# Routing spread over three attentions, and the second sequence's rotary parts from the plain product alone

## The edit

The routing is done later. Choosing the first expert moves from ahead of the first attention into its step 1, the second choice to steps 2 to 6; the count and the offsets move into the second attention, the slots, the gates and the experts of the tiles into the third. The second sequence is projected and turned like the later ones: no swapped product, two products of 64 partitions, and a sum, which for the two query parts stays on GpSimd. `PACE` goes from 11 to 15, so the loads of weights start one sequence later. Each transfer of a burst of rows now waits only for the transfer of the same place in the burst before. The diff is whole.

```diff
--- before.py
+++ after.py
@@ -53,7 +53,7 @@
 
 SCAT_BURST = 4
 
-PACE = 11
+PACE = 15
 
 LOOP_ROUNDS = 8
 LOOP_END = LOOP_ROUNDS * WBUFS
@@ -435,14 +435,6 @@
 
             return 1 if b == NSEQ - 2 else 5
 
-        def plain_bank(b, part):
-
-            return B[0] if b == 1 else B[part % 2]
-
-        def swapped_bank(b, part):
-
-            return B[1] if b == 1 else B[2 + part % 2]
-
         def half_cols(half):
 
             return slice(half * SEQ // 2, (half + 1) * SEQ // 2)
@@ -595,7 +587,7 @@
             def second_turned_half(part):
 
                 pool.wait_ge(proj_free, 4 + part + 1)
-                pool.tensor_tensor(QT[1][part], RT[0][0], RT[0][1], ALU.subtract).then_inc(qk_done, 1)
+                pool.tensor_tensor(QT[1][part], RT[0][0], RT[0][1], ALU.add).then_inc(qk_done, 1)
 
             def slots(k):
 
@@ -619,6 +611,7 @@
             pool.tensor_copy(BFC[:].rearrange("p a b -> p (a b)"), CST[:, 0:3 * P]).then_inc(prep, 1)
             for part in range(2):
                 turned_half(part)
+            second_turned_half(0)
             pool.wait_ge(lg_out, 1)
             pool.wait_ge(r_top, 2)
             pool.tensor_tensor(DIF, TOP[:, 1, :], TOP[:, 0, :], ALU.subtract).then_inc(r_sh, 1)
@@ -627,11 +620,10 @@
             pool.tensor_scalar(WST[:], W3[:, 3, :], SCL[:, 0:1], 0.5, ALU.mult, ALU.mult).then_inc(w_ready, 1)
             pool.tensor_scalar(HB[:], VEC[:, V_BDEC:V_BGATE + 1], 0.5, None, ALU.mult).then_inc(w_ready, 1)
 
-            second_turned_half(0)
+            second_turned_half(1)
             pool.wait_ge(r_cnt_out, 1)
             pool.wait_ge(r_scan, 1)
             pool.tensor_tensor(POS0, LOWER, EXB[:, :, 0:NT].rearrange("p e n -> p n e"), ALU.add).then_inc(r_pos, 1)
-            second_turned_half(1)
             pool.wait_ge(r_pos, 1)
             pool.wait_ge(r_carry, 1)
             pool.tensor_tensor(by_sequence(POS1), by_sequence(POS0), of_sequence(carried(CARRY)), ALU.add).then_inc(r_pos, 1)
@@ -652,10 +644,7 @@
 
                 for i in range(SCAT_BURST):
                     n = group * SCAT_BURST + i
-                    if burst and i == 0:
-                        for j in range(SCAT_BURST - 1):
-                            pool.wait_ge(scat[j], 16 * burst)
-                    if burst and i == SCAT_BURST - 1:
+                    if burst:
                         pool.wait_ge(scat[i], 16 * burst)
                     pool.indirect_dma_start(
                         out=slots_x, out_offset=bass.IndirectOffsetOnAxis(ap=SLOT[:, k, n:n + 1], axis=0),
@@ -848,17 +837,17 @@
 
                 if part == 0 and b == 0:
                     pe.wait_ge(ld_wqk, 16 * 2)
-                free = 4 * b + (part if b == 1 else {0: 0, 1: 0, 2: 1, 3: 2}[part])
+                free = 4 * b + {0: 0, 1: 0, 2: 1, 3: 2}[part]
                 if free > 0:
                     pe.wait_ge(proj_free, free)
-                if b == 1 and part == 1:
+                if b == 2 and part == 1:
                     pe.wait_ge(r_cnt_out, 1)
                 if part == 3 and b == 0:
                     pe.wait_ge(cvo_done, 1)
                 if part < 3:
-                    mm = pe.matmul(plain_bank(b, part)[:], WQK[:, part, :], xt, start=True, stop=True)
-                    if b < 2:
-                        mm = pe.matmul(swapped_bank(b, part)[:], WQS[:, part, :], xt, start=True, stop=True)
+                    mm = pe.matmul(B[part % 2][:], WQK[:, part, :], xt, start=True, stop=True)
+                    if b == 0:
+                        mm = pe.matmul(B[2 + part % 2][:], WQS[:, part, :], xt, start=True, stop=True)
                 else:
                     for i in (2, 3, 0, 1):
                         if i == 0:
@@ -911,7 +900,7 @@
                         pe.wait_ge(o_done, c)
                 else:
                     pe.wait_ge(o0_done, TPS * b + COMBINE_AFTER[k] + 1)
-                if b == 1 and k == 4:
+                if b == 2 and k == 4:
                     tile_experts()
                 reg = B[6 + k % 2][:, 0:P]
                 for j in range(i + 1):
@@ -922,7 +911,7 @@
             def count():
 
                 pe.wait_ge(r_m, 1)
-                pe.wait_ge(proj_free, 5)
+                pe.wait_ge(proj_free, 8)
                 pe.matmul(B[1][:, NT * E:2 * NT * E], ONB[:], MB, start=True, stop=True)
                 pe.matmul(B[1][:, 0:NT * E], lowb, MB, start=True, stop=True).then_inc(r_cnt, 1)
 
@@ -942,7 +931,7 @@
                         composite(1)
                     if b == 0 and k == 2:
                         composite(2)
-                    if b == 0 and k == 3:
+                    if b == 1 and k == 1:
                         count()
                     if not last and k in PROJECT_AT[b == 0]:
                         project(b + 1, 1 - u, PROJECT_AT[b == 0].index(k))
@@ -1413,11 +1402,6 @@
                     dve.tensor_tensor(second, B[2 + part % 2][:], ROPE[:, tab + 1, :], ALU.mult).then_inc(proj_free, 1)
                     return
                 dve.wait_ge(qk_done, 3 * b + part)
-                if b == 1:
-                    dve.tensor_tensor(first, plain_bank(b, part)[:], ROPE[:, tab, :], ALU.mult)
-                    dve.tensor_tensor(second, swapped_bank(b, part)[:], ROPE[:, tab + 1, :], ALU.mult
-                                      ).then_inc(proj_free, 1)
-                    return
                 dve.tensor_tensor(first, bank[:], ROPE[:, tab, :], ALU.mult)
                 dve.tensor_tensor(second[0:half], bank[half:P, :], ROPE[half:P, tab + 1, :], ALU.mult)
 
@@ -1427,14 +1411,10 @@
                 bank = B[part % 2]
                 half = P // 2
                 first, second = RT[0]
+                dve.tensor_tensor(second[half:P], bank[0:half, :], ROPE[0:half, tab + 1, :], ALU.mult
+                                  ).then_inc(proj_free, 1)
                 if b == 1 and part < 2:
                     return
-                if b == 1:
-                    dve.wait_ge(proj_free, 4 * b + (part + 1))
-                    dve.tensor_tensor(QT[u][part], first, second, ALU.subtract).then_inc(qk_done, 1)
-                    return
-                dve.tensor_tensor(second[half:P], bank[0:half, :], ROPE[0:half, tab + 1, :], ALU.mult
-                                  ).then_inc(proj_free, 1)
                 dve.wait_ge(proj_free, 4 * b + (part + 1))
                 dve.tensor_tensor(QT[u][part], first, second, ALU.add).then_inc(qk_done, 1)
 
@@ -1464,17 +1444,20 @@
                 for k in range(NS):
                     row_max(b, k)
                     if b == 0 and k == 1:
-                        mark(0)
-                        choose(1)
+                        choose(0)
                     if not (first and k == 0):
                         denominator(b if k else b - 1, (k - 1) % NS)
                     if b == 0 and k == 2:
+                        mark(0)
+                    if b == 0 and k == 4:
+                        choose(1)
+                    if b == 0 and k == 6:
                         mark(1)
-                    if b == 0 and k == 4:
+                    if b == 1 and k == 2:
                         offsets()
-                    if b == 0 and k == 5:
+                    if b == 1 and k == 4:
                         tile_ends()
-                    if b == 0 and k == 6:
+                    if b == 1 and k == 5:
                         carries()
                     if k in (5, 6):
                         combine(b, k - 5)
@@ -1484,11 +1467,11 @@
                         rope_begin(b + 1, ROPE_AT[b == 0].index(k))
                     if k - 1 in ROPE_AT[b == 0] and not last:
                         rope_end(b + 1, 1 - u, ROPE_AT[b == 0].index(k - 1))
-                    if b == 1 and k == 0:
+                    if b == 2 and k == 0:
                         later_tiles()
-                    if b == 1 and k == 1:
+                    if b == 2 and k == 1:
                         gates()
-                    if b == 1 and k == 2:
+                    if b == 2 and k == 2:
                         ends_passed()
                     if last and k == 7:
                         c_turn(0, 0)
@@ -1508,7 +1491,6 @@
             for part in range(3):
                 rope_begin(0, part)
             first_difference()
-            choose(0)
             attend(0, 0, first=True)
             for b in range(1, NSEQ):
                 attend(b, b % 2, last=b == NSEQ - 1)
@@ -1953,7 +1935,7 @@
                 n = NS * b + k
                 act.wait_ge(pv_done, n + 1)
                 act.wait_ge(rd_done, n + 1)
-                if b == 1 and c == 2:
+                if b == 2 and c == 2:
                     tile_experts()
                 reg = B[6 + k % 2][:, 0:P]
                 act.activation(O0[c], reg, ACT.Copy, scale=RD[:, k:k + 1]).then_inc(o0_done, 1)
@@ -1989,12 +1971,12 @@
                         values(0, 0)
                     if not (first and k == 0):
```

(6 more changed lines are left out.)

## What the kernel has to compute

```python
k = apply_rope(x @ Wk.T)
v = x @ Wv.T
q = apply_rope(jnp.einsum('btd,hkd->bhtk', x, Wq))
scores = jnp.einsum('bhtk,bsk->bhts', q, k) * scale      # causal mask
out = jnp.einsum('bhts,bsk->bhtk', softmax(scores), v)
...
xr = x.reshape(x.shape[:-1] + (d // 2, 2))                # apply_rope
out = jnp.stack([xr[..., 0] * cos - xr[..., 1] * sin, xr[..., 1] * cos + xr[..., 0] * sin], axis=-1)
...
probs = softmax(x @ router_w.T)
token_probs, probs_idx = top_k(probs, 2)
out = sum over experts of gate * (gelu(x @ wg.T + bg) * (x @ w1.T + b1)) @ w2.T + b2
```

## Where the time went without the edit

| | |
|---|---|
| time, median of 3 | 540.62 us (540.11 to 548.57) |
| time of the profiled execution | 538.87 us |
| its span | 537.0 us |
| TensorE matmul busy | 510.7 us (95%) |
| VectorE busy | 384.9 us (72%) |
| ScalarE busy | 312.5 us (58%) |
| GpSimd busy | 243.2 us (45%) |
| granted TensorE clock, mean | 0.990 of full speed |

### Its profile

How to read it: one execution, slowest core, us unless ns; L and a number is a source line. 1 busy time by engine, 2 the same in 40 slices (tenths; PEclk the granted TensorE clock), 3 DMA queues, 4 the chain that set the end, 5 groups by cost and what they waited for, 6 DMA issues and landing times.

```text
span 537.0 us, 12322 instructions
## 1 busy us (share of the span) xinstructions
PE 510.7 (95%) x3148; PEld 385.5 (72%) x3149; DVE 384.9 (72%) x1110; ACT 312.5 (58%) x828; POOL 243.2 (45%) x251
## 2 busy tenths in 40 slices
PE   9999998687898999999999999999999999999997
PEld 5756575565665789999999999989965545545544
DVE  6767974655759456777767877978777887798664
ACT  5644464343544776566666677858576576657522
POOL 4422666667560013333335664553645556624310
PEclk9999999798999999999999999999999999999999
DMA  8910032232455035656568765646410000000001
GB/s 251 400 60 1 21 117 83 82 106 79 150 168 35 1 84 145 145 141 152 137 156 219 185 173 123 182 125 167 125 60 20 0 21 20 21 1 21 21 0 39
DMA packets 85284, 54.19 MB, mean 101 GB/s; under 512 B 53088, under 2 KB 70016, under 8 KB 85104
## 3 DMA queue, kind: packets, MB, share of 16 engines
q1 hardware_dynamic: 80912, 44.66, 32.4%
q0 software_dynamic: 4320, 8.92, 4.6%
HBM read 37.82 MB, written 15.74 MB: 100 GB/s over the span
## 4 chain that ended last, share of the span: by engine, by line
PE 80%; DVE 8%; issue 7%; ACT 2%; POOL 2%; DVEq 1%; ACTq 0%; another core or an unknown queue 0%; POOLq 0%
PE bank L996 11%; PE bank L1014 10%; PE bank L1005 10%; PE bank L918 6%; PE bank L1127 5%; PE bank L1133 5%; PE bank L878 5%; PE bank L1159 4%; PE bank L859 3%; PE bank L894 3%; PE bank L866 2%; DVE AR L1456 1%; PE bank L1066 1%; PE bank L1107 1%; POOL RSTD L580 1%
## 5 line engine op out<-in xcount | busy, mean ns | idle before, releaser
L696 POOL DMA_INDIRECT rows_y<-YO,W1E x71 | 73.4, 1033 | 126.0 <-DVE YO L1530 122.4
L2031 ACT ACTIVATE AR<-bank,BGT 128x128 f32<-128x128 f32 x284 | 81.2, 368 | 67.8 <-PE bank L996 64.5
L1547 DVE SCALAR_TENSOR_TENSOR AR<-bank,B1T,AR 128x128 f32<-128x128 f32 x284 | 79.8, 343 | 12.7 <-ACT AR L2031 7.0
L660 POOL DMA_INDIRECT slots_x<-XR,SLOT x64 | 64.2, 1003 | 34.5 <-issue 22.8
L996 PE MATMUL bank<-AR,WGE 128*128 128x128 f32 x568 | 76.1, 277 | 1.9 <-issue 0.9
L1014 PE MATMUL bank<-W2E,AR 128*128 x568 | 75.1, 275 | 0.3 <-DVE AR L1547 0.3
L1005 PE MATMUL bank<-AR,WGE 128*128 128x128 f32 x568 | 75.0, 275 | 0.0
L996 PEld LDWEIGHTS bank<-AR,WGE 128*128 128x128 f32 x568 | 69.4, 192 | 5.7 <-issue 4.6
L1934 ACT ACTIVATE AR<-bank,AR 128x512 f32<-128x512 f32 (+1 forms) x64 | 33.8, 528 | 67.3 <-DVE AR L1456 53.0
L1014 PEld LDWEIGHTS bank<-W2E,AR 128*128 128x128 f32 x568 | 69.1, 192 | 0.5 <-issue 0.5
L1005 PEld LDWEIGHTS bank<-AR,WGE 128*128 128x128 f32 x568 | 69.1, 192 | 0.0
(11 more groups left out here) (220 smaller groups left out, 906.0 us busy)
## 6 DMA issues: line engine op xcount, KB each, us to landing
WGE<-in_wgu SPq DMA_DIRECT2D x71, 256.0 KB
XG<-slots_x SPq DMA_DIRECT2D x140, 32.0 KB
slots_x<-W1E SPq DMA_DIRECT2D x7, 585.0 KB, 8.9
X<-in_x SPq DMA_DIRECT2D x8, 256.0 KB, 7.0
SPARE<-in_wgu SPq DMA_DIRECT2D x8, 256.0 KB
W2E<-in_w SPq DMA_DIRECT2D x8, 256.0 KB
XR<-rows_y SPq DMA_DIRECT2D x8, 256.0 KB, 2.9
XNT<-rows_y SPq DMA_DIRECT2D x8, 256.0 KB, 3.3
```

The costliest lines, as they stand in the source:

```text
L660: pool.indirect_dma_start(out=slots_x, out_offset=bass.IndirectOffsetOnAxis(ap=SLOT[:, k, n:n + 1], axis=0), in_=XR[:, n, :], in_offset=No ...
L696: pool.indirect_dma_start(out=rows_y, out_offset=bass.IndirectOffsetOnAxis(ap=DST[:, j:j + 1], axis=0), in_=YO[q % 2][:], in_offset=None). ...
L1547: s = dve.scalar_tensor_tensor(out=HT[u][:, c, :], in0=B[3 + u][:, c * P:(c + 1) * P], scalar=B1T[:, bass.ds(e, 1), c], in1=ZB[u][:, c, :] ...
L2031: act.activation(ZB[u][:, c, :], B[1 + u][:, c * P:(c + 1) * P], ACT.Gelu, bias=BGT[:, bass.ds(e, 1), c]).then_inc(c_gelu, 1)
```

## Measured

| | before | after |
|---|---|---|
| median of ten runs side by side | 545.71 us (539.5 to 553.25) | 593.79 us (592.54 to 595.05) |
| span of the profiled execution | 537.0 us | 591.8 us |
| TensorE matmul busy | 510.7 us (95%) | 513.8 us (87%) |
| mean granted TensorE clock | 0.990 | 0.936 |

What follows compares the result with a forecast made beforehand. The prediction took TensorE as the limit in the first attentions, VectorE close behind. 3.5 us gained in the first attention, 1.0 ahead of it, 1.0 given back later: net 3.5, 537 us from 540.6, range 531 to 543.

Steps and rivals of the forecast that it cites:

- the new waits of the burst: In GpSimd's transfers of rows: the changed waits, like the later weight loads, were counted as nothing.
- The strongest way to the other side: Rows and weights crowd each other, the last row transfer slips another 12 us, experts start some 8 us late: 545 us.
- the 176 forecast: End of the row transfers: one attention later, about 18 us, near 176 us less the first stages' saving, instead of 160.2.
- The lateness: After the attentions: last tags near 190 instead of 175.4 us, still hidden; first tiles near 181 us, before they are needed.
- The start: Ahead of the first attention: the first choice, four operations totalling 1.7 us, moves inside it; 1.0 us gained.
- The 3.5 us in the first attention: Gain there from 3.6 us less TensorE passes, 2.0 us more VectorE products, and about 4 us of offsets and carries leaving.

## Looking back

### Why the prediction was wrong

**The step that failed.** The prediction said 537 us, 3.5 us faster than the 540.6 of the first runs, and counted the new waits of the burst "as nothing". The kernel took 593.8 us, 9.4% more than before, and these waits are the main cause of it: they cost 47 to 49 us. In the kernel before, with nothing changed but the wait of each row transfer (for the one of the same place in the burst before, instead of for three of the four at the start of a burst), one run took 589.6 us, beside 13 runs of the unchanged kernel between 530.7 and 556.0 us with a median of 542.3. In the changed kernel with the old wait alone put back the median was 545.1 us. With the old wait GpSimd stood 10.7 us in all for landed transfers; with the new one 0.3, and the 64 transfers went out one every 1.27 us with next to no pause.

**The mechanism.** While GpSimd issues indirect transfers that way, TensorE's signals reach the others late. In the changed kernel, scores that TensorE had ended at 96.2, 106.4 and 114.7 us were taken up by VectorE 14.0, 29.2 and 51.7 us later, the last one 0.8 us after the last transfer had been issued, while VectorE's signals reached ScalarE in under 0.3 us. From 97 to 165 us TensorE was busy for 12.4 us of 68. A pause in the issuing is enough to cure it, without a wait for a landed transfer: with a fill of 1.07 us on GpSimd ahead of each burst of four transfers but the first, and the new waits in place, the changed kernel took 539.9 us and the kernel before 521.7. Whether the pause works by itself or by what lands in it is open. Why it is TensorE's signals that queue up is not shown; that they come late, in order and only while the issuing goes on, is.

**The sum of the hole.** At the second row maximum of the third attention the changed kernel was 2.5 us behind; at the sixth of the fourth attention, after the hole, it was 66.2 us behind (172.8 against 106.7). By the last row maximum of the attentions it had won back 11.1, since the kernel before has small holes later and the changed one, with its transfers done, has none: from the one row maximum to the other the kernel before took 81.3 us, the changed one 70.2, and the kernel before with the new wait and the fills 70.5. That leaves 55.0 us, beside 54.8 in the span.

**The strongest way to the other side** was named as rows and weights crowding each other, with the experts starting 8 us late, 545 us. It is not what happened: the transfers ended at 165.6 us, earlier than the 176 forecast. Putting PACE back to 11 alone left the time at 594.3 us in one run, in which the loads of weights were held up in the hole as well. The lateness itself was real once the hole was gone: in the changed kernel with the fills the last transfer began at 181.2 us, and VectorE waited 10.5 us for the first tiles. The prediction had the first tiles come "a few us" before they are needed.

**The clue that was passed over.** The chain of waits of the kernel before already had two pieces of "issue", time in which an engine waited for nothing that the profile shows:

```profile
90.88 3.61 issue
...
95.33 3.06 issue
```

Between them, from 92.7 to 94.1 us, TensorE, VectorE and ScalarE did nothing at all and only GpSimd went on with its transfers. The prediction does not mention them. With the new wait and the fill the kernel before took 521.2 to 523.9 us, 1.5% less than the two quickest of the eight runs beside it (528.2 and 532.2), and its span fell from 537.0 to 520.3 us.

**The gain ahead of and in the first attention.** The start was right: the first row maximum came 1.2 us earlier (27.64 against 28.84), 1.0 was forecast. The 3.5 us in the first attention were wrong. Taking 3.6 us of passes from TensorE and adding 2.0 us to VectorE gave nothing: the first row maximum of the second attention came at 53.11 us instead of 52.80. The value projection of the second sequence waits until VectorE has read the last of the key product, and TensorE stood there 2.8 us instead of 1.1. With the rotary part alone in the kernel before it stood there 3.7 us, and the third attention came 1.9 us later. The other 0.6 of the 2.5 us behind is left to the spread routing, by difference only, and after a start that was 1.2 us earlier. All in all the change without its new wait is 0.8% slower (0.1 to 1.5; some 1.8% by the quickest runs of both), where 0.6% faster was forecast.

### What to carry to other kernels

A stream of indirect transfers from GpSimd can need a pause every few transfers while other engines live on TensorE's signals, as here. A wait that ends a burst may be there, knowingly or not, for its pause and not for its order; so before loosening one, look for stretches where all engines are idle with the releasers "issue" or "remote" and only GpSimd is busy, and try a short fill in its place. Work taken from one engine of a hand-over counts only if the wait at the next hand-over does not grow: here the freed time of TensorE went into waiting for the added product.

### What the runs showed of the hardware

- Signals from TensorE came up to 51.7 us late while GpSimd issued indirect transfers of 0.97 us with 0.30 us between them. The eight copies of 0.20 us that the changed kernel has among its sixteen bursts did not help; a fill of 1.07 us in each burst of four did. The kernel before narrows it: its small holes lie where two bursts in a row began after pauses of under 1.0 us (0.64 and 0.85, 0.91 and 0.99), and with the fills, where no pause was under 1.25 us, there was none. Nothing between was tried.
- It is not data that was in the way: in the hole the DMA engines were at 0.18 and VectorE was busy 6.2 us of 68. The Trainium skill, page "SBUF — State Buffer", section "SBUF: two separate sides", describes a different coupling, in which certain operations of VectorE keep GpSimd from writing the descriptors of its transfers. The trace shows the reverse here: the transfers kept their pace and the others stood.
- Idle time had a second price, the granted TensorE clock. It had two levels, 1.00 and 0.50 of full speed (2.4 and 1.2 GHz). In the hole it was at 0.50 from 112 to 156 us, where TensorE worked for 6.1 us, and its mean from 97 to 165 us was 0.57. From 172 to 180 us, with TensorE busy for 7.2 of the 8 us, it was 0.59, and then 1.00. In the first attention TensorE did nothing from 46 to 48 us while it waited for the value projection; the clock was 0.70 in the two microseconds behind it, 0.50 in the next two and 1.00 from 54 us on. The mean between 28 and 54 us was 0.93, against 1.00 in the kernel before.
- The kernel before spread from 528 to 562 us beside the one with the fills, whose four runs lay within 2.7 us. That this spread comes from the same late signals fits, but was not tested.
